# Raw rotary products of quad 0 as operands of fp32 first scores

## What was changed

For quad 0 the four products of a unit are no longer rounded or split. With queries summed by GpSimd and stacked as sum0, sum1, sum1, sum0, and each head's four raw key products stacked beneath each other, one fp32 matmul over 128 partitions gives the whole score. Second scores of heads 0 to 3 then hold only the three rows that shift by the maximum. The order of units becomes (0,1), (0,0), (0,2), (1,0), (1,1), (1,2), written as (quad, unit); the last one's second half is projected inside the loop. The raw operands go straight from SBUF to SBUF in 40 transfers. Rotating quad 1 uses other scratch places, and VectorE waits there for the raw transfers. Value products use four banks, and zero matmuls (`keep_busy`) stand in new places.

```diff
+RAW_HEADS = QUAD
+RAW_QUERIES = (0, 1, 1, 0)
+UNIT_ORDER = [(0, 1), (0, UNIT_Q), (0, 2)] + [(g, u) for g in range(1, QUADS) for u in range(UNITS)]
+FIRST_UNITS = UNIT_ORDER[:5]
+UNIT_AT = {0: (1, 2)} | {QUAD * g - 7 + u: (g, u) for g in range(2, QUADS) for u in range(UNITS)}
...
+            def stack_raw_queries(h, part):
+                rows, source = slice(HALF * h, HALF * (h + 1)), unit_place(0, UNIT_Q)[:, 2 * part, :]
+                for a in range(4):
+                    if RAW_QUERIES[a] == part:
+                        sp.dma_start(QS[HALF * a:HALF * (a + 1), h, :].bitcast(F32),
+                                     source[rows, :]).then_inc(raw_queries_loaded[h], 16)
+            def stack_raw_chunk(h, c, a):
+                rows, cols = slice(HALF * h, HALF * (h + 1)), slice(c * CHUNK, (c + 1) * CHUNK)
+                sp.dma_start(KS[HALF * a:HALF * (a + 1), h, cols].bitcast(F32),
+                             rt[rows, c, a, :]).then_inc(raw_keys_loaded[h][c], 16)
...
+            for half in range(2):
+                sp.wait_ge(products_ready, 4 * unit_no(0, 1) + 2 * half + 2)
+                for h in range(2):
+                    for a in (2 * half, 2 * half + 1):
+                        stack_raw_chunk(h, 0, a)
+            for part in range(2):
+                sp.wait_ge(first_sums_ready, part + 1)
+                for h in range(2):
+                    stack_raw_queries(h, part)
+            for half in range(2):
+                sp.wait_ge(products_ready, 4 * unit_no(0, 2) + 2 * half + 2)
+                for h in range(2):
+                    for a in (2 * half, 2 * half + 1):
+                        stack_raw_chunk(h, 1, a)
+            for h in range(2, RAW_HEADS):
+                for part in range(2):
+                    stack_raw_queries(h, part)
+                stack_raw_keys(h)
...
-            for unit in FIRST_UNITS:
-                if unit != QUICK_UNIT:
-                    rotate(*unit)
+            sum_first_queries()
+            for unit in FIRST_UNITS[3:]:
+                rotate(*unit)
...
-            for unit in FIRST_UNITS[:-2]:
-                round_unit(*unit)
-            copy_keys(0)
             begin_max(0)
-            round_unit(*FIRST_UNITS[-2])
-            copy_keys(1)
+            round_unit(1, UNIT_Q)
             begin_max(1)
...
+                    elif (g, u) == (1, 1):
+                        for h in range(RAW_HEADS):
+                            dve.wait_ge(raw_queries_loaded[h], 16 * 4)
+                    elif (g, u) == (1, 2):
+                        for h in range(RAW_HEADS):
+                            for c in range(2 if h < 2 else 1):
+                                dve.wait_ge(raw_keys_loaded[h][c], 16 * 4)
...
-                if unit == QUICK_UNIT:
-                    rotate_quickly()
...
             multiply_values(2)
+            multiply_values(3)
             transpose_group(1, 1)
-            multiply_values(3)
+            keep_busy(3, 7)
             transpose_group(1, 2)
...
+                keys, queries = KS[:, slot, :], QS[:, h % Q_RING, :]
+                if h < RAW_HEADS:
+                    keys, queries = keys.bitcast(F32), queries.bitcast(F32)
...
+                rows = slice(DK, DK + AUX) if h < RAW_HEADS else slice(0, DK + AUX)
+                if h >= RAW_HEADS:
+                    pe.wait_ge(keys_copied, h - RAW_HEADS + 1)
...
-            for unit in FIRST_UNITS:
-                for half in range(2):
-                    project(*unit, half)
-                keep_busy(ZEROS_BEHIND[unit], 2)
+            for half in range(2):
+                project(0, 1, half)
+            for half in range(2):
+                project(0, UNIT_Q, half)
+            keep_busy(4, ZERO_BANK)
+            for half in range(2):
+                project(0, 2, half)
+            project(1, UNIT_Q, 0)
+            keep_busy(3, ZERO_BANK)
+            project(1, UNIT_Q, 1)
+            keep_busy(3, ZERO_BANK)
+            project(1, 1, 0)
+            keep_busy(4, ZERO_BANK)
...
-            for part in range(3):
-                first_scores(0, part)
+            first_scores(0, 0)
+            project(1, 1, 1)
+            first_scores(0, 1)
+            first_scores(0, 2)
+            first_scores(1, 0)
+            first_scores(1, 1)
             transpose_max(0)
-            first_scores(1, 0)
+            project(1, 2, 0)
             max_rows(0)
-            first_scores(1, 1)
```

More of the change, by code:

```diff
@@ L60 @@
 FILL_START = 12
-ZEROS_BEHIND = {(0, 0): 0, (0, 1): 0, (0, 2): 20, (1, 0): 6, (1, 1): 0, (1, 2): 0}
 Y_BANK, MAX_BANK, PROJ_BANK = 5, 6, 7
+VALUE_BANKS = (4, Y_BANK, 3, MAX_BANK)
+ZERO_BANK = 4
 K_RING = 5
@@ L74 @@
 UNIT_Q = 0
[L75 to L82, removed]
+RAW_HEADS = QUAD
+RAW_QUERIES = (0, 1, 1, 0)
+UNIT_ORDER = [(0, 1), (0, UNIT_Q), (0, 2)] + [(g, u) for g in range(1, QUADS) for u in range(UNITS)]
+FIRST_BANKS = (MAX_BANK, PROJ_BANK, Y_BANK, MAX_BANK, PROJ_BANK, Y_BANK, MAX_BANK, PROJ_BANK,
+               Y_BANK, PROJ_BANK, Y_BANK, PROJ_BANK)
+FIRST_FILLS = len(FIRST_BANKS)
+FIRST_UNITS = UNIT_ORDER[:5]
+UNIT_AT = {0: (1, 2)} | {QUAD * g - 7 + u: (g, u) for g in range(2, QUADS) for u in range(UNITS)}
 def fills_until(h):
-    return FIRST_FILLS + 2 * sum(1 for at in UNIT_AT if at <= h)
+    return 2 * len(FIRST_UNITS) + 2 * sum(1 for at in UNIT_AT if at <= h)
 def cols_of(block):
@@ L102, in unit_no, with rounded_units, key_loads @@
 def unit_no(quad, unit):
-    return UNITS * quad + unit
-def pool_units(quad, unit):
-    return unit_no(quad, unit) + 1 - ((quad, unit) > QUICK_UNIT)
+    return UNIT_ORDER.index((quad, unit))
+def rounded_units(quad, unit):
+    return unit_no(quad, unit) - unit_no(1, UNIT_Q) + 1
+def key_loads(h):
+    return 16 * 4 * (h // K_RING + (h % K_RING >= RAW_HEADS))
 def macaron(nc, x_in, halo_in, w_in, b_in, wv_in, wo_in, bv_in, bo_in, rope_k_in, rope_q_in, wr_t, wk_t, wv_t, mu_in,
@@ L235, in macaron @@
         part_rests_ready = sem("part_rests_ready")
-        quick_sums_ready = sem("quick_sums_ready")
-        quick_rests_ready = sem("quick_rests_ready")
+        first_sums_ready = sem("first_sums_ready")
+        raw_queries_loaded = [sem(f"raw_queries_loaded{h}") for h in range(RAW_HEADS)]
+        raw_keys_loaded = [[sem(f"raw_keys_loaded{h}_{c}") for c in range(CHUNKS)] for h in range(RAW_HEADS)]
         q_stored = sem("q_stored")
@@ L291, in unit_parts, with unit_place @@
             return parts_k[:, quad % 2, part, (unit - 1) * CHUNK:unit * CHUNK]
+        def unit_place(quad, unit):
+            cols = slice(0, unit_cols(unit))
+            if (quad, unit) == (0, UNIT_Q):
+                return parts_k[:, 1, 2:4, :].rearrange("p a (b n) -> p (a b) n", n=CHUNK)[:, :, cols]
+            if (quad, unit) == (1, UNIT_Q):
+                return PT[:, 1, 0:4 * NQ].rearrange("p (a n) -> p a n", n=NQ)
+            if (quad, unit) == (1, 1):
+                return parts_k[:, 1, :, CHUNK:S]
+            return rt[:, 0 if quad == 0 and unit == 1 else 1 if quad == 0 else unit_no(quad, unit) % 2, :, cols]
         def query_columns(part, g):
@@ L333, in _ @@
                          ones[:, :].unsqueeze(1).to_broadcast([AUX, K_RING, S])).then_inc(keys_ones_loaded, 16)
+            sp.wait_ge(residual_updated, 3)
+            sp.dma_start(x1_dram[:, 1:PITCH, :].rearrange("s p e -> p s e"),
+                         X[0:PIECE, 0:BLOCKS, :]).then_inc(x1_stored, 16)
+            sp.dma_start(x1_dram[:, 0, :], X[0:BLOCKS, HALO_TILE, :]).then_inc(x1_stored, 16)
+            sp.wait_ge(x1_stored, 32)
+            sp.dma_start(XQ[:, :, :], x1_dram.rearrange("s p e -> (s p) e").rearrange("(t p) e -> p t e", p=QT)
+                         ).then_inc(xq_loaded, 16)
@@ new lines, in stack_raw_keys @@
+            def stack_raw_keys(h):
+                rows = slice(HALF * h, HALF * (h + 1))
+                for a in range(4):
+                    sp.dma_start(KS[HALF * a:HALF * (a + 1), h, :].rearrange("p (c n) -> p c n", c=CHUNKS).bitcast(F32),
+                                 rt[rows, :, a, :]).then_inc(raw_keys_loaded[h][0], 16)
+            for half in range(2):
[3 more added lines that the diff above has]
+                        stack_raw_chunk(h, 0, a)
@@ L335, in stack_queries @@
             def stack_queries(g):
[L337 removed]
+                sp.wait_ge(part_rests_ready, 2 * rounded_units(g, UNIT_Q))
                 for h in range(QUAD):
@@ L362, in stack_keys @@
                 for a in range(4):
[L363 to L367, removed]
+                    if h % QUAD == 0 and a == 2:
+                        sp.wait_ge(part_rests_ready, 2 * rounded_units(g, UNITS - 1))
                     sp.dma_start(KS[HALF * a:HALF * (a + 1), slot, :].bitcast(F32),
                                  parts_k[rows, g % 2, a, :]).then_inc(k_loaded[slot], 16)
-            for g in range(QUADS):
+            for g in range(1, QUADS):
                 stack_queries(g)
@@ L449, in _, with sum_first_queries @@
```

(126 more changed lines are left out.)

35 lines of the change are left out of this document (7 added, 28 removed).

## The program it belongs to

```python
x = x + 0.5 * ffn(layernorm(x))          # r * (relu(k)^2 @ W_v), with token shift
q = (ln(x) @ wq.T + bq), k = ..., v = ...
q = q * cos + rotate(q) * sin            # rotary position, the same for k
scores = q @ k.T / 8, causal
x = x + softmax(scores) @ v @ wo.T + bo
x = x + 0.5 * ffn(layernorm(x))
```

## Where the time went without the edit

| | |
|---|---|
| median of 3 runs | 173.53 us (172.86 to 174.29) |
| the profiled execution's own time | 173.03 us |
| its span (slowest of 8 cores; the others from 167.1) | 171.2 us |
| PE / DVE / POOL / ACT busy | 154.9 / 116.4 / 77.4 / 65.2 us |
| granted TensorE clock, mean of this core | 0.91 |

### One profiled run, no edit

The page is one execution under the profiler, slowest core; times in us unless marked ns, Lnnn a source line. Parts: engine busy times, 40 slices in busy tenths (PEclk is TensorE's granted clock), DMA queues, the critical chain, the costliest instruction groups (busy, mean ns, idle before and its releaser), DMA issues.

```text
span 171.2 us, 3088 instructions; the slowest of 8 cores (167.1 to 171.2 us)
## 1 busy us (share of the span) xinstructions
PE 154.9 (90%) x1033; PEld 131.2 (77%) x1033; DVE 116.4 (68%) x349; ACT 65.2 (38%) x144; POOL 77.4 (45%) x94
## 2 busy tenths in 40 slices
PE   7799987799655989999899999999999999998990
PEld 2258775665344979899799999999999999998570
DVE  1664784699938854676977889977667776634532
ACT  3046435433254470425336134256243433335020
POOL 5452856098395190308699706599723000000200
PEclk9999995589975555899999999999999999999999
DMA  3899960014999519972462694471876000000001
GB/s 50 219 233 287 289 237 2 0 44 104 241 236 215 157 19 251 248 173 64 125 131 56 147 200 104 117 176 32 183 154 141 2 4 0 0 4 0 0 0 34
DMA packets 12853, 20.02 MB, mean 117 GB/s; under 512 B 2347, under 2 KB 8598, under 8 KB 12837
## 3 DMA queue, kind: packets, MB, share of 16 engines
q1 hardware_dynamic: 12837, 19.82, 48.3%
HBM read 8.93 MB, written 2.43 MB: 66 GB/s over the span
## 4 chain that ended last, share of the span: by engine, by line
PE 65%; DVE 15%; POOL 7%; DMA 5%; issue 4%; SPq 1%; ACT 1%; DVEq 0%; POOLq 0%
PE PS L1062 22%; PE PS L1025 8%; PE PS L1000 7%; PE PS L1079 6%; DVE rt L739 5%; PE PS L986 5%; PE PS L1041 3%; PE PS L894 3%; DVE early L768 3%; DMA X<-in_x 2%; DMA KS<-parts_k 2%; DVE rt L750 2%; POOL parts_q L461 2%; POOL ws L420 1%; PE PS L1047 1%
## 5 line engine op out<-in xcount | busy, mean ns | idle before, releaser
L1062 PE MATMUL PS<-early,XN 128*128 128x264 f32 (+7 forms) x256 | 47.3, 320 | 0.0
L768 DVE TENSOR_TENSOR early<-PS,early 128x231 f32<-128x231 f32 (+6 forms) x112 | 32.8, 293 | 11.6 <-PE PS L1011 5.8
L1062 PEld LDWEIGHTS PS<-early,XN 128*128 128x128 f32 x256 | 38.7, 196 | 2.0
L457 POOL TENSOR_TENSOR rt<-rt 128x512 f32<-128x512 f32 (+1 forms) x22 | 23.3, 1080 | 18.6 <-DVE rt L739 18.6
L1000 PE MATMUL PS<-QS,KS 128*128 128x264 f32 (+7 forms) x128 | 29.0, 332 | 1.7 <-DMA KS<-parts_k 1.7
L593 ACT ACTIVATE early<-PS 128x496 f32<-128x496 f32 (+1 forms) x48 | 21.0, 503 | 16.4 <-PE PS L1025 16.4
L1000 PEld LDWEIGHTS PS<-QS,KS 128*128 128x128 f32 x128 | 22.5, 218 | 2.4 <-issue 2.1
L739 DVE SCALAR_TENSOR_TENSOR rt<-PS,b_all,rope_k 128x512 f32<-128x512 f32 x32 | 22.2, 743 | 1.9 <-PE PS L986 1.6
L461 POOL TENSOR_TENSOR parts_k<-rt,parts_k 128x512 f32<-128x512 f32 x14 | 18.0, 1305 | 4.9 <-ACT parts_k L570 4.9
L579 ACT ACTIVATE early<-PS 128x264 f32<-128x264 f32 x16 | 6.2, 390 | 36.4 <-PE PS L1011 36.4
L1025 PE MATMUL PS<-QB,KB 67*128 67x264 f32 (+7 forms) x128 | 18.7, 291 | 0.4 <-DVE QB L783 0.4
(11 more groups left out here) (108 smaller groups left out, 211.6 us busy)
## 6 DMA issues: line engine op xcount, KB each, us to landing
KS<-parts_k SPq DMA_DIRECT2D x64, 128.0 KB, 2.9
q_scratch<-parts_q SPq DMA_DIRECT2D x16, 132.0 KB, 2.5
QS<-q_scratch SPq DMA_DIRECT2D x8, 264.0 KB, 4.0
rope_k<-in_rope_k SPq DMA_DIRECT2D x2, 1024.0 KB, 14.4
QB<-q_scratch SPq DMA_DIRECT2D x4, 264.0 KB, 4.8
rt<-in_w SPq DMA_DIRECT2D x4, 256.0 KB, 6.6
rope_q<-in_rope_q SPq DMA_DIRECT2D x1, 528.0 KB, 11.4
X<-in_x SPq DMA_DIRECT2D x2, 256.0 KB, 4.3
```

Of the source, the lines that this page charges most:

```text
L457: pool.tensor_tensor(place[:, 2 * half, :], place[:, 2 * half, :], place[:, 3 - 2 * half, :], ALU.add).then_inc(sums_ready, 1)
L768: dve.tensor_tensor(place, PS[:, bank_of(h, part), start:start + cols_of(b)], place, ALU.max).then_inc(max_steps, 1)
L1062: done = pe.matmul(PS[:, Y_BANK, b * PITCH:NQ], XN[:, b, :], PT[:, h % 2, col:col + cols_of(b)], start=(b == 0), stop=(b == PARTS[2][-1][0]))
```

## On the chip

Slower: a run takes 5.8% more time than it did.

The changed kernel took 184.25 us (median of 4 runs, 182.4 to 185.21) against 173.51 us before: a ratio of 1.0581, 95% interval 1.0483 to 1.068. The ratios and intervals in this document leave out slow runs, in which a die shows a lower granted clock and a longer span. By its ratio the changed kernel is slower by 10.1 us. The profiled execution took 184.68 us with a span of 182.8 us on its slowest core (the others from 176.1); before, the span was 171.2 us.

What follows compares the result with a forecast made beforehand. The prediction took TensorE as the limit once the head loop runs, with the loop starting late. Minus 2 us (earlier start), plus 2 to 3 (fp32 scores), minus 1 to 2 (clock) came near nothing: 173.2 us, range 169.0 to 177.5.

Steps and rivals of the forecast that it cites:

- Transfer times: Ahead of the loop: 40 serial issues at 0.63 us each; head 0's first scores start near 43 and 47, against 49.7.
- The start of the second scores: Ahead of the loop: second scores of head 0 start perhaps 1 to 3 us earlier than 56.27; minus 2 in total.
- the bad case: Products of (1,2) wait on the last raw keys, landing near 58; with half clock until about 69 us, about 177 us.
- fp32 passes in the loop: In the loop: fp32 scores of 2.2 heads add 2.0 us at full clock; an earlier clock rise returns about 2 us.
- the sum: Loop terms: plus 2 to 3 us, minus 1 to 2 us; with minus 2 us ahead of the loop, near nothing.
- strongest way to the other side: Clock at half until about 69 us, 2.2 fp32 heads costing near 4 us, (1,2) waiting for raw keys: together about 177 us.

## Review

### Why the prediction was wrong

The forecast was 173.2 us, 169.0 to 177.5; the kernel took 184.25 us.

**The main cause.** The 40 small transfers of raw operands are issued one after another, about 0.65 us apart, from 31.8 to 58.0 us. VectorE stands in front of a wait for the queries of all four heads, 18.0 us long, with the maxima of head 0 behind it in its program. With the place of the query products changed, and nothing else but which engine guards it, the kernel took 177.94 us, 4.6 us above the old kernel instead of 10.1. With the issues shared by SyncE and ScalarE and the wait kept, it took 175.57 us, 2.5 us above. So 7.6 of the 10.1 us hang on the serial issue, and 5.5 come back by removing VectorE's wait alone. The two do not add: with both edits it took 175.64 us, since ScalarE's own issues then held its copy for the maxima, and VectorE waited 7.7 us for that.

**Transfer times: right.** The prediction priced an issue at 0.63 us and had the first scores of head 0 start near 43 us and the rest near 47. They started at 42.2 and 47.4.

**The start of the second scores: this is the step that failed.** The prediction said that "second scores of head 0 start perhaps 1 to 3 us earlier than 56.27". They started at 63.5, and on the average of the eight cores 7.5 us later than before. It followed TensorE's inputs and took it that VectorE was free for the maxima. The diff has, in `products` for unit (1,1), a wait for `raw_queries_loaded` of all four heads, and VectorE's program has that call ahead of `maximum(0, part)`. The prediction's own rate gives the answer: the queries of head 3 are transfers 33 to 36, 31.8 + 36 x 0.63 = 54.5 us, and 1.9 us of landing make 56.4; measured, VectorE went on at 56.9. A wait of the same kind was named for the raw keys and unit (1,2), only as the bad case; the query wait, which comes earlier in the program, was not.

**fp32 passes in the loop: the sum about right, its parts not all.** The prediction priced the fp32 scores of 2.2 heads in the loop at 2.0 us at full clock and counted on 1 to 2 us back, since the denser work would bring the clock back sooner. Measured over the eight cores, the first pass of the loop (from one head's second scores to the next head's) grew by 2.9 us and the second shrank by 1.4. Both mechanisms exist. With fp32 scores put into the old kernel alone it took 172.89 against 173.2 us: there the clock was back in full within 4 us of its fall, or did not fall, where the old kernel had half for 17 to 24 us. In the changed kernel without its fp32 passes the clock came back at 74 to 78 us instead of 66 to 70, so that taking the passes out gained only 1.1 us (182.49 us). One part was priced too low: at half clock the fp32 scores of a head cost 2.8 us (a first pass of 10.0 against 7.2 us, both at 0.50 granted) and not 2.1. The projection that was moved into the loop, about 1.3 us of the first pass, was not in the sum at all, so that the sum comes out about right is in part luck.

**The clock ahead of the loop.** In the changed kernel's slowest core the clock was granted in full until about 48.0 us and at half from there. TensorE had been 3.7 us busy in the 10 us before, with two stands of 3.0 and 3.3 us for raw transfers. So the clock fell behind these, ahead of the hole that VectorE's wait made. That hole took it once more on other cores: on core 0 the granted clock was back at 1.00 from 52 to 54 us, and at 0.50 again from 56 us on, while TensorE stood for the maxima. The Trainium skill, page "TensorE: Matmul & The Clock Gate", part 1, says that the throttled clock is the default and that activity releases it; the traces agree, as the granted clock went from 1.00 to 0.50 behind the stands.

**The first pass of the loop.** On the slowest core it took 10.0 us instead of 5.9, with 9.35 us of TensorE work at a granted clock of 0.50. The prediction's strongest way to the other side priced the fp32 heads at half clock near 4 us over the loop. The 4.1 us are about this size, but about 1.3 of them are the projection. This core kept half clock until 79 us; the seven others took 8.2 to 9.1 us and had the clock back at 66 to 70 us.

**Issuing engines.** The Trainium skill, page "DMA: Bandwidth & Descriptors", section "Issuing engines are not separate DMA queues", says that issuing from several engines saves only the sequencer's time to start a transfer, "which is usually small relative to the DMA itself". Here a transfer of 64 KB took 0.59 us to issue and 2.0 us to land, and forty in a row made that small time the bound: with the issues shared the kernel is 2.5 us above the old one instead of 10.1. The measurement decides.

What stays open: with the issues shared the kernel is still about 2.5 us above the old one. There VectorE's wait and ScalarE's own issues both held the maxima of head 0 until 48 us. Issues on an engine with nothing waiting behind them, or the query wait together with a moved projection, were not tried, nor were the new order of units and the new places of the zero matmuls taken back alone.

### What to carry to other kernels

When a change turns a few large transfers into many small ones, multiply the issue time by the count, and for every wait on such a transfer find its number in the row: the data of the fourth head is late even if only the first is needed now. Then read each in-order engine's program around the new wait and ask what stands behind it; a guard for reusing a buffer can sit in front of the critical step of a wholly different operand. And price added matmul work together with the clock of the stretch: work that fills a hole can be free, and a new hole makes all that follows dearer.

### What the runs showed of the hardware

- Two-pass fp32 first scores for four heads in the old kernel, 32 more matmul instructions (1033 to 1065), left the time unchanged (0.9981, 0.9944 to 1.0019). The granted clock was at 0.50 for 17 to 24 us on each of the eight cores without them, and for 0 to 4 us with them.
- At a granted clock of 0.50 throughout, the two-pass fp32 scores of one head (1192 columns) made a pass of the loop 2.8 us longer than one-pass scores of the same operands (10.0 against 7.2 us).
- SyncE and ScalarE issued transfers side by side at full pace: four in 2.66 us and four in 2.48 us, both from 31.89 us on, where one engine alone needed 5.08 us for eight. The last four of each, of 128 KB, took 3.61 and 4.68 us side by side, where one engine alone needed 2.58 us for four.
- In the kernel with the issues shared by two engines the granted clock averaged 0.99 from 36 to 46 us, 0.75 over the 5.0 us in which TensorE was 0.01 us busy, and was 0.50 for the next 12.8 us, although TensorE was busy for 9.36 of the last 10.0 of them.
